# Attention step of a transformer block: x turned in another bank and one step earlier in the order, gate weights multiplied once, state product moved

## The edit

Of TensorE's work in a step: the transposes of x and of the second norm's x are written into the bank of q|k instead of the bank of the gate sums, and wait for the copy of the turned q and k; ScalarE modulates both at the end of its step instead of at the start of the next. The product Wgk1 @ Wgk2 is made once in the set-up, split in a high and a low part, and is the second half of a g|z projection of 512 columns; its bias comes by a matmul over 33 rows. V has a projection and weight tiles of its own. The gate sums and the router's scores stand ahead of the transposes of q and k; the state product is written into the gate sums' bank and stands behind the output product, behind the exponentials; the output is turned beside it, behind the addition to the state. On VectorE the routing's operations stand ahead of the residual's, two one-hot and two pick operations are one each, and the low part of h is taken at the step's end.

```diff
-        p_u, p_w, p_oT = (p_a[:, i, 0:D] for i in range(3))
+        p_w, p_oT = p_a[:, 1, 0:D], p_a[:, 2, 0:D]
-        p_x, p_x2 = p_cum[:, 0:D], p_cum[:, D:2 * D]
-        p_ot = p_gz[:, 0:D]
+        p_x, p_x2 = p_qk[:, 0:D], p_qk[:, D:2 * D]
+        p_u, p_ot = p_cum[:, 0:D], p_cum[:, D:2 * D]
...
# ScalarE
+            def modulated_x(c):
+                act_e.wait_ge(xT_ready, c + 1)
+                after(act_e, hT_lo_ready, c)
+                modulate(hT, p_x, 0, hT_ready)
+                after(act_e, proj_ready, c)
+                act_e.wait_ge(hT_ready, c + 1)
+                A.copy(hT_hi_r, hT[:]).then_inc(hT_hi_ready, 1)
...
-                if front:
-                    act_e.wait_ge(xT_ready, f + 1)
-                    after(act_e, r_ready, f)
-                    modulate(hT, p_x, 0, hT_ready)
-                    after(act_e, proj_ready, f)
-                    act_e.wait_ge(hT_ready, f + 1)
-                    A.copy(hT_hi_r, hT[:]).then_inc(hT_hi_ready, 1)
-                    act_e.wait_ge(r_ready, f + 1)
-                    after(act_e, z_ready, f)
-                    A.copy(rT[0:RANK, :], p_v[0:RANK, D:D + P]).then_inc(rT_ready, 1)
...
                     A.copy(oT[:], p_oT).then_inc(oT_taken, 1)
+                if nextx:
+                    modulated_x(s + 2)
+                if finish:
+                    act_e.wait_ge(x2T_ready, s)
+                    after(act_e, score_ready, s - 1)
+                    modulate(h2T, p_x2, 4, h2T_ready)
...
# VectorE, set-up
+            V.tensor_copy(bz_hi_r[:], bz[:]).then_inc(w_gate_hi, 1)
+            dve.wait_ge(w_gate_hi, 1)
+            V.tensor_tensor(bz_hi_r[32:33, :], bz[32:33, :], bz_hi_r[32:33, :].bitcast(F32), ALU.subtract)
+            dve.wait_ge(w_gate_turned, 1)
+            V.tensor_copy(wgk1T[:], p_v[0:RANK, 0:KD * P]).then_inc(w_gate_copied, 1)
+            dve.wait_ge(w_gate_product, 1)
+            product = p_gz[:].rearrange("p (j n) -> p j n", j=KD)
+            V.tensor_copy(wgz_hi_r[:, :, D:2 * D], product).then_inc(w_gate_hi, 1)
+            dve.wait_ge(w_gate_hi, 2)
+            V.tensor_tensor(wgz_r[:, :, D:2 * D], product, wgz_hi_r[:, :, D:2 * D].bitcast(F32),
+                            ALU.subtract).then_inc(w_gate_split, 1)
...
# VectorE, step: after the gate's logarithm and before silu and the residual
+                if route:
+                    dve.wait_ge(score_ready, r + 1)
+                    ro.then(V.tensor_tensor(score[:], p_tr[:, 0:E], br_all[:], ALU.add), apart=True)
+                    ro.then(V.max(top[:], score[:]), apart=True)
+                    ro.then(V.max_index(top_i[:], top[:], score[:]))
+                    V.tensor_tensor(gap[:], top[:, 1:2], top[:, 0:1], ALU.subtract).then_inc(gap_ready, 1)
+                    ro.then(V.tensor_copy(top_f[:], top_i[:, 0:TOP]))
+                    ro.then(V.tensor_tensor(hot[:], iota_e[:].unsqueeze(1).to_broadcast([P, TOP, E]),
+                                            top_f[:].unsqueeze(2).to_broadcast([P, TOP, E]), ALU.is_equal))
+                    V.tensor_tensor(chosen[:], hot[:, 0, :], hot[:, 1, :], ALU.add).then_inc(chosen_ready, 1)
...
-                    for j in range(TOP):
-                        ro.mark(V.tensor_tensor_reduce(pick[j][:], hot[j][:], slot[:], 1.0, 0.0, ALU.mult, ALU.add,
-                                                       pos_f[:, j:j + 1]))
+                    ro.mark(V.tensor_tensor(pick[:], hot[:], slot[:].unsqueeze(1).to_broadcast([P, TOP, E]), ALU.mult))
...
+                        V.tensor_reduce(pos[u][:], pick[:], AX_X, ALU.add).then_inc(pos_ready, 1)
...
+                if nextx:
+                    dve.wait_ge(hT_hi_ready, f + 2)
+                    V.tensor_tensor(hT_lo_r, hT[:], hT_hi_r.bitcast(F32), ALU.subtract).then_inc(hT_lo_ready, 1)
...
# TensorE, step
-                    for j in range(KD):
-                        last = mm(p_v[0:RANK, D:D + P], wgk1[:, j, :], hT[:, j, :], j == 0, j == KD - 1)
-                    last.then_inc(r_ready, 1)
-                    pe.wait_ge(hT_hi_ready, f + 1)
-                    after(pe, silu_ready, f)
-                    after(pe, o_stats, s)
-                    project(p_gz[:, 0:D], wvg_hi_r[:, :, D:2 * D], wvg_r[:, :, D:2 * D])
-                    pe.wait_ge(rT_ready, f + 1)
-                    mm(p_gz[:, D:2 * D], rT[:], wgk2[:], True, True).then_inc(z_ready, 1)
-                    project(p_v[:, 0:D], wvg_hi_r[:, :, 0:D], wvg_r[:, :, 0:D])
-                    after(pe, qkT_taken, f)
+                    project(p_gz[:], wgz_hi_r, wgz_r, more=True)
+                    mm(p_gz[:, D:2 * D], ones33_r[:], bz_hi_r[:], False, True).then_inc(gz_ready, 1)
...
+                    project(p_v[:, 0:D], wv_hi_r, wv_r)
+                    after(pe, h2T_ready, s - 1)
                     project(p_qk[:], wqk_hi_r, wqk_r).then_inc(proj_ready, 1)
                 if finish:
                     pe.wait_ge(o_ln_ready, s)
...
                     transposes(p_w, o_ln, KD, owT_ready)
+                if front:
+                    pe.wait_ge(g_ready, f + 1)
+                    after(pe, o_stats, s)
...
+                    for n, sums in enumerate((upto_half, ones)):
+                        last = mm(p_cum[:, n * D:(n + 1) * D], sums[:], log_gz[:, D:2 * D], True, True)
+                    last.then_inc(cum_ready, 1)
+                if route:
+                    pe.wait_ge(h2T_ready, s - 1)
...
+                        last = mm(p_tr[:, 0:E], h2T[:, j, :], wr[:, j, :], j == 0, j == KD - 1)
+                    last.then_inc(score_ready, 1)
                 if front:
                     pe.wait_ge(qk_taken, f + 1)
                     transposes(p_qk, qk[v], 2 * KD, qkT_ready)
...
                     output_of_block(0)
                     output_of_block(1).then_inc(o_ready, 1)
...
+                    after(pe, o_stats, s)
+                    if front:
+                        pe.wait_ge(e_ready, f + 1)
                     for j in range(KD):
                         last = mm(p_u[:, j * P:(j + 1) * P], qk[u][:, D + j * P:D + (j + 1) * P],
                                   vn[u][:, j * QUADS:(j + 1) * QUADS], True, True)
                     last.then_inc(u_ready, 1)
...
+                if front:
+                    pe.wait_ge(qkT_taken, f + 1)
+                turn(s + 1, 1 - u, not isinstance(s, int) or s + 2 < NC, not isinstance(s, int) or 1 <= s <= NC)
                 if back:
                     pe.wait_ge(oT_taken, s + 1)
-                    if front:
-                        pe.wait_ge(silu_ready, f + 1)
+                    pe.wait_ge(u_taken, s + 1)
                     transposes(p_ot, oT, KD, ot_ready)
```

More of the change, by code:

```diff
@@ L56, in build @@
     ID = D + E
-    RANKS = D + P
+    RANKS = D
     PAIRS = D // (2 * HD)
@@ L108, in build @@
         wqk = w2_hi[:, 0:KD * 2 * D].rearrange("p (j n) -> p j n", j=KD)
-        wvg = w2_hi[:, KD * 2 * D:2 * KD * 2 * D].rearrange("p (j n) -> p j n", j=KD)
-        wqk_r, wvg_r = (w2_hi_r[:, i * KD * 2 * D:(i + 1) * KD * 2 * D].rearrange("p (j n) -> p j n", j=KD)
+        wgz = w2_hi[:, KD * 2 * D:2 * KD * 2 * D].rearrange("p (j n) -> p j n", j=KD)
+        wqk_r, wgz_r = (w2_hi_r[:, i * KD * 2 * D:(i + 1) * KD * 2 * D].rearrange("p (j n) -> p j n", j=KD)
                         for i in range(2))
@@ L113, in build @@
         wgk1 = sb("wgk1", [P, KD, RANK])
-        wgk2 = sb("wgk2", [RANK + 1, D])
+        wgk2 = sb("wgk2", [RANK, D])
+        wgk1T = sb("wgk1T", [RANK, KD * P])
+        bz = sb("bz", [33, D])
+        bz_r = rounded(bz)
+        bz_hi = sb("bz_hi", [33, D])
+        bz_hi_r = rounded(bz_hi)
+        ones33 = sb("ones33", [33, P])
+        ones33_r = rounded(ones33)
         wr = sb("wr", [P, KD, E])
@@ L199, in build @@
         state_end = in_w2.take(D)
-        wqk_hi_r, wvg_hi_r = in_w3.take_rounded(KD, 2 * D), in_w3.take_rounded(KD, 2 * D)
+        wqk_hi_r, wgz_hi_r = in_w3.take_rounded(KD, 2 * D), in_w3.take_rounded(KD, 2 * D)
+        wv_hi_r = in_w3.take_rounded(KD, D)
+        wv_r = in_w3.take_rounded(KD, D)
+        wv = w2_lo[:, in_w3.at - KD * D:in_w3.at].rearrange("p (j n) -> p j n", j=KD)
         ln_host = sb("ln_host", [P, 4 * HALVES * ROW])
@@ L217, in build @@
         top_f = sb("top_f", [P, TOP])
-        hot = [sb(f"hot{j}", [P, E]) for j in range(TOP)]
+        hot = sb("hot", [P, TOP, E])
         chosen = sb("chosen", [P, E], BF16)
@@ L225, in build @@
         slot = sb("slot", [P, E])
-        pick = [sb(f"pick{j}", [P, E]) for j in range(TOP)]
-        pos_f = sb("pos_f", [P, TOP])
+        pick = sb("pick", [P, TOP, E])
         pos = [sb(f"pos{i}", [P, TOP], U32) for i in range(2)]
@@ L311, in build @@
         ln_scales_ready = sem("ln_scales_ready")
-        r_ready = sem("r_ready")
-        rT_ready = sem("rT_ready")
-        z_ready = sem("z_ready")
+        gz_ready = sem("gz_ready")
+        w_gate_turned = sem("w_gate_turned")
```

(149 more changed lines are left out.)

12 lines of the change are left out of this document (3 added, 9 removed).

## The computation

```python
# x [1, 4096, 256]; 16 heads of 16; gate rank 16; 8 experts, 2 per token, hidden 1024
sa, ca, ga, sb, cb, gb = modulation rows from (silu(c) @ wmod)
h = layernorm(x) * (1 + ca) + sa
q, k, v = h @ Wq, h @ Wk, h @ Wv
gate = exp(log_sigmoid(h @ Wgk1 @ Wgk2 + bgk2) / 16)
for t in range(4096):                       # per head
    state = state * gate[t] + outer(v[t], k[t])
    out[t] = state @ q[t]
out = (layernorm(out) * gamma + beta) * silu(h @ Wg)
x = x + ga * (out @ Wout)
h = layernorm(x) * (1 + cb) + sb
w = softmax over the 2 best of (h @ Wr + br)
x = x + gb * sum_e w[e] * (gelu(h @ W1[e] + b1[e]) @ W2[e] + b2[e])
```

## Where the time went without the edit

| what | value |
|---|---|
| time, median of 3 runs | 1012.97 us (1010.79 to 1014.01) |
| time of the profiled execution | 1017.69 us |
| its span | 1015.8 us |
| TensorE matmuls busy | 851.1 us (84%) |
| VectorE busy | 680.2 us (67%) |
| ScalarE busy | 452.1 us (45%) |
| GpSimd busy | 382.8 us (38%) |
| mean granted TensorE clock | 0.953 |

### Profiler output for the unedited kernel

How to read it: one execution, slowest core, us unless ns; L and a number is a source line. 1 busy time by engine, 2 the same in 40 slices (tenths; PEclk the granted TensorE clock), 3 DMA queues, 4 the chain that set the end, 5 groups by cost and what they waited for, 6 DMA issues and landing times.

```text
span 1015.8 us, 23482 instructions
## 1 busy us (share of the span) xinstructions
PE 851.1 (84%) x7033; PEld 739.9 (73%) x7034; DVE 680.2 (67%) x1650; ACT 452.1 (45%) x1196; POOL 382.8 (38%) x401
## 2 busy tenths in 40 slices
PE   5888888878878788788732998999999998999992
PEld 4565666656656566566522998999999998999992
DVE  3377877877877877787662674767467476675851
ACT  1566566566556656656411433333333332333330
POOL 4124433433433433443320244343534434354433
PEclk9799999999999999999855998999999999999997
DMA  6311111111111111111113324242424224322222
GB/s 232 138 33 38 48 48 37 47 47 40 51 42 48 42 42 53 37 43 47 39 64 107 100 45 126 45 121 48 125 43 123 44 45 123 48 43 52 42 34 29
DMA packets 53188, 65.01 MB, mean 64 GB/s; under 512 B 5953, under 2 KB 48658, under 8 KB 53010
## 3 DMA queue, kind: packets, MB, share of 16 engines
q1 hardware_dynamic: 29906, 36.00, 10.9%
q0 software_dynamic: 13440, 18.36, 10.0%
q10 hardware_dynamic: 9792, 10.03, 3.5%
HBM read 39.47 MB, written 24.90 MB: 63 GB/s over the span
## 4 chain that ended last, share of the span: by engine, by line
PE 43%; DVE 20%; issue 15%; DMA 11%; ACT 6%; DVEq 2%; SPq 1%; ACTq 1%; POOL 1%; POOLq 0%
PE p_a L1093 22%; DMA out_dram<-host_n,tok 8%; PE p_cum L1093 6%; DVE w_hi L864 5%; PE p_qk L1093 4%; PE p_gz L1093 4%; PE p_v L1093 4%; DMA ln_host<-expert_rows 2%; PE p_qk L1112 2%; ACT acts L716 2%; DVE host_o L879 1%; DVE st_x L809 1%; DVE pick L962 1%; DVE o_tok L967 1%; PE p_a L1259 1%
## 5 line engine op out<-in xcount | busy, mean ns | idle before, releaser
L634 POOL DMA_INDIRECT out_dram<-host_n,tok x72 | 148.0, 2055 | 265.6 <-DMA out_dram<-host_n,tok 184.6
L1093 PE MATMUL p_a<-w_hi_r,acts_r 128*128 x1152 | 209.6, 281 | 2.8 <-POOL w_lo_r L646 2.6
L1093 PEld LDWEIGHTS p_a<-w_hi_r,acts_r 128*128 128x128 f32 x1152 | 179.5, 189 | 3.4 <-issue 3.4
L1093 PE MATMUL p_a<-w_lo_r,acts_r 128*128 x576 | 161.6, 281 | 0.0
L771 ACT ACTIVATE x_host<-p_a,mods 128x256 f32<-128x256 f32 x72 | 36.8, 562 | 195.8 <-PE p_a L1259 194.5
L1093 PEld LDWEIGHTS p_a<-w_lo_r,acts_r 128*128 128x128 f32 x576 | 109.0, 189 | 0.0
L586 POOL TENSOR_TENSOR ln_host<-w_parts,gam 128x256 f32<-128x256 f32 x32 | 23.1, 722 | 208.8 <-DVE w_parts L910 208.8
L1055 DVE CAST acts_r<-acts 128x2048 fp32r<-128x2048 f32 x36 | 45.2, 1254 | 75.7 <-ACT acts L762 75.4
L611 POOL DMA_INDIRECT expert_rows<-rows,pos x64 | 64.7, 1010 | 54.2 <-DVE pos L978 31.9
L1057 DVE TENSOR_TENSOR acts_r<-acts,acts_r 128x2048 fp32r<-128x2048 f32 x36 | 82.5, 2292 | 1.2
L864 DVE TENSOR_TENSOR w_hi<-p_a,upto 128x1024 f32<-128x1024 f32 x64 | 75.2, 1216 | 0.3 <-PE p_a L1093 0.3
(11 more groups left out here) (204 smaller groups left out, 1913.2 us busy)
## 6 DMA issues: line engine op xcount, KB each, us to landing
w<-in_L_ffn_W_dram SPq DMA_DIRECT2D x16, 1024.0 KB, 7.7
ln_host<-expert_rows ACTq DMA_DIRECT2D x36, 272.0 KB, 3.0
host_x<-in_L_attn_x_dram SPq DMA_DIRECT2D x64, 128.0 KB, 2.1
out_dram<-x SPq DMA_DIRECT2D x32, 128.0 KB, 1.7
expert_rows<-pad_rows SPq DMA_DIRECT2D x16, 136.0 KB, 1.7
acts<-in_L_wmod_dram SPq DMA_DIRECT2D x1, 1536.0 KB, 6.5
out_dram<-host_n,tok POOLq DMA_INDIRECT x72, 4.4
b_all<-in_L_ffn_b_dram SPq DMA_DIRECT2D x1, 1024.0 KB, 7.6
```

The source lines that it names most:

```text
L634: nc.gpsimd.indirect_dma_start(out=out, out_offset=bass.IndirectOffsetOnAxis(ap=tok[u][:, h:h + 1], axis=0), in_=y_out[u][:, h, :], in_off ...
L1093: return nc.tensor.matmul(dst, lhsT, rhs, start=start, stop=stop, skip_group_check=True)
```

## On the chip

Run time went down by 4.4%.

The kernel after takes 969.79 us (966.65 to 970.27, 4 runs) against 1011.88 us (1010.39 to 1014.01, 4 runs) on the same chip: a ratio of 0.9562, 95% interval 0.9516 to 0.9608.

A forecast was written before the change was run, and what follows sets the result against it. Neither TensorE nor VectorE was taken as full; waits between them bound the attention stage. 2.0 + 0.35 - 1.1 - 0.3 = 0.95 us a step, 29 over 31 steps; 1013 - 29 + 5 = 989 us, range 972 to 1008.

The forecast's parts named there:

- TensorE and VectorE are both short of full, and the waits decide: Attention stage: in a typical 100 us TensorE is busy 82.5, VectorE 77.8; time goes where one waits for the other.
- Two waits of VectorE, 0.67 and 1.34 us, go, and one of 1.1 us for the router's scores comes: VectorE, each step: gate's logarithm and routing work fill two waits, 2.0 us removed; a router-score wait of about 1.1 comes.
- The merged operations save 0.35 us: Line 962, each step: two accumulating reductions become one small product and one small reduction, about 0.35 us removed, by estimate.
- The routing's serial steps cost 0.3 us: VectorE, each step: routing steps that now each wait for the last add about 0.3 us.
- Set-up costs 5 us: Before the first projection, paid once: five more vector operations and two round trips to TensorE, about 5 us.
- The other side: VectorE as only chain, state's sum before output turned back: further 1.2 us a step, 1020 us; chance of slower 0.14.

## Afterwards

### Why the direction was right and the size wrong

The main cause of the 42 us: a step of the attention stage follows VectorE nearly all the way round, and VectorE's list of work and waits got shorter. A step took 14.86 us and takes 13.06 in the profiled executions, 1.80 less. VectorE's work fell by 0.8 us a step (11.6 to 10.9), its waits by 1.1 (2.4 to 1.3), and the short gaps between its operations rose by 0.1.

The largest part that a run shows is the merged routing operations. With the two one-hot and the two pick operations put back in their old form, and all else of the change left in, the kernel took 990.07 us instead of 969.79 and a step was 0.53 us longer. Of the waits, 0.67 us went because the gate's logarithm now stands ahead of the operation that waits for the root of x's variance; the trace shows this, and no run undoes it. The 1.34 us for the output product became 1.10 for the router's scores.

The new order itself holds two moves that need each other: on VectorE the routing stands in front of the residual, where it runs while TensorE makes the output product, and on TensorE the gate sums stand in front of the output, so that the exponentials are ready when VectorE asks for them. With the routing put back behind the residual the kernel took 1074.03 us, 16.26 us a step; with the gate sums and their exponentials put back behind the output it took 1033.74 us, 15.03 us a step. Both are slower than the kernel before, which took 1014.14 and 1012.67 us in the executions taken beside them. But part of that is TensorE's clock, which fell in both (to 0.87 to 0.90, and 0.91 to 0.93, against 1.00). An estimate: the masks and the logarithm of these two kernels wait for TensorE and ScalarE 1.0 and 0.6 us a step longer than in the kernel with both moves; were that all the clock's doing, their steps would be 15.3 and 14.4 us at full clock, on either side of the 14.86 of before. So undoing either move gives back most of the gain or all of it; that one move alone is worse than neither is not shown. Nor do these runs show how the gain divides between the moves.

The rest of the change (x turned a step earlier and in another bank, V's own projection, the gate's second product and its copy, the place of the state product) was not undone piece by piece, so what it gives, or makes possible, is open but for one product of TensorE's.

- *TensorE and VectorE are both short of full, and the waits decide.* Right in the main. TensorE's own work fell by 0.5 us a step (12.2 to 11.7 busy). Running the low-rank gate product again ahead of the projection gave 975.28 us, a step longer by 0.21 us for 0.61 us of matmuls, so this saved work is a minor part.
- *Two waits of VectorE, 0.67 and 1.34 us, go, and one of 1.1 us for the router's scores comes.* Right in mechanism and nearly in size. Both are gone, the new one is 24.2 us in 22 steps, 1.10 each. Two small waits that the sum left out, for the residual's root (5.1 us in 20 steps) and ahead of the low part of h (3.6 us), went too, and two of 0.3 us in every other step came: 1.1 us a step in place of 0.9.
- *The merged operations save 0.35 us.* Too small. Only the picks were counted, and only in part; the one-hot pair is merged as well, and the cast behind the picks went. The durations of the whole group sum to 1.63 us a step before and 0.80 after. Merged alone in the kernel before they took 0.55 us a step off VectorE's work and 0.40 off the step (1006.84 us), as 0.34 us came back as a wait for the exponentials. All of VectorE's work fell by 0.8 us a step. Two more operations became shorter, the normalising of the residual's rows (0.63 to 0.48 us on average) and the first product with the weights (0.43 to 0.22). They stayed at 0.63 and 0.43 with the operations merged alone, so this came with the rest of the change; why is not shown.
- *The routing's serial steps cost 0.3 us.* They cost about 0.1. From the scores to the chosen experts VectorE takes 203.27 to 204.74, 1.47 us; before, the addition took 0.16 and the rest 1.38 us, from 209.38 to 210.76, with the normalising of the residual's rows between them. Of those 1.54 us the merging of the one-hot pair took 0.19 off, counted above, so the chain should have taken 1.35.
- *Set-up costs 5 us.* It cost 2. The gate's projection was indeed ready 5 us later: ScalarE takes it up at 32.58 instead of 27.62. But the gate sums no longer stand behind the transposes of q and k: from there to the first sums it was 33.30 - 27.62 = 5.7 us and is 35.28 - 32.58 = 2.7. The matmuls in between also ran faster, a pair of the q|k projection 0.63 us instead of 1.05: the granted clock was 0.50 from 27 to 34 us before and is 1.00 from 27 to 36 us after. The forecast did not reckon with that part.
- *The other side: the addition to the state, ahead of the turning of the output, becomes the only chain and costs 1.2 us.* VectorE did become the chain nearly throughout, but the wait for the turned output is 3.4 us in 23 steps, 0.15 each.

In numbers: the forecast was 989 us from 0.95 us a step and 5 us of set-up; 969.79 us and 1.80 us a step were measured. The step of the forecast that failed is the sizing of VectorE's list, above all the term for saved work: 0.35 us was set down and 0.8 came. A further 0.2 us is the cost of the serial steps, set too high, and 0.2 the small waits left out. Over 31 steps these 0.85 us are 26 us; with the 3 us of set-up, and less the 2.7 us that the part behind the last sums took longer, they account for a profiled span that fell by 51 us where the sum has 24. The medians fell by 42. Why the part behind the last sums took longer is not explained; the change does not touch it, and it took 520.0 to 532.5 us in the seven profiled executions.

### What to carry to other kernels

When several engines run fixed lists in a ring, price a reordering by walking the busiest engine's list under the new order and asking at each operation when its input is there; a move that fills one wait may only carry the time to the next one. Here the routing ahead of the residual without the early gate sums left VectorE 2.54 us in front of v's product. Count every operation that a merge removes, casts and accumulator reads too, and ask what waits behind them: the same merge was worth 0.40 us a step where a new wait appeared and 0.53 where none did. Before one half of a change is judged on its own, look at the granted clock in its trace, since a slower clock can turn a small loss into a large one.

### What the runs showed of the hardware

A tiny VectorE operation can take four times its time beside GpSimd. The lines are of the kernel after, the pick's product of 16 columns, in two steps that follow each other, with the GpSimd operation beside it:

```profile
208.26 0.73 POOL L615 TENSOR_TENSOR acts<-host_s,w_parts 128x256 f32<-128x256 f32 x1 [0.97 <-DVE host_s L978]
208.29 0.73 DVE L985 TENSOR_TENSOR pick<-hot,slot 128x16 f32<-128x16 f32 x1
...
221.41 0.17 DVE L985 TENSOR_TENSOR pick<-hot,slot 128x16 f32<-128x16 f32 x1
221.45 0.73 POOL L615 TENSOR_TENSOR acts<-host_s,w_parts 128x256 f32<-128x256 f32 x1 [1.03 <-DVE host_s L978]
```

Started 0.03 us behind GpSimd it takes 0.73 us and ends with it; started 0.04 us ahead it takes 0.17. The Trainium skill, "SBUF — State Buffer", "Who interferes with whom", says that a VectorE operation with two SBUF inputs and a GpSimd operation that reads SBUF share a port pair, and that the one that starts second is blocked until the first is through; the two rows agree on the VectorE side. The two durations alternate from step to step, so the mean of that operation (464 ns) is a duration it never has: from 100 to 400 us it is 174 ns at least and 726 in the median.

TensorE's granted clock fell in the two kernels with one move undone. In the kernel before, with waits of up to 1.4 us, the granted clock from 100 to 400 us is 1.00, the 2.4 GHz level. With the routing moved behind the residual TensorE stood idle for 1.9 and 0.7 us close together, and over 2 us of the work behind them it was granted 0.50, the 1.2 GHz level, and was back at 1.00 within 4 us. The mean was 0.87 to 0.90 in that stage. The Trainium skill, "TensorE: Matmul & The Clock Gate", "HAM oscillation — how this bites in real kernels", tells of kernels whose wait in each round lowers the clock anew each time; with the routing behind the residual the rows agree, as the slow stretch comes back in one step after another (at 211, 228 and 245 us). The length of the waits does not settle it, though. With the gate sums behind the output TensorE waits 1.12 and 0.63 us in a step, about as long as the 1.24 and 0.60 us in a step of the kernel before, and still its clock was at 0.50 from 245 to 250 us, and 0.91 to 0.93 on average. What sets the two apart is not shown.
